# Recommendation tower: nine tables by one-hot sums instead of eight, with the work after them in another order

**Trace summary.** One profiled execution on the slowest core, in us unless ns is written; L12 is line 12 of the kernel. 1 busy time (PEld: TensorE's weight loads), 2 busy tenths in 40 slices (PEclk: granted clock), 3 DMA queues, 4 the chain that ended last, 5 costly groups with the idle time before them and its releaser, 6 DMA issues.

```text
span 126.3 us, 2429 instructions
## 1 busy us (share of the span) xinstructions
PE 109.1 (86%) x946; PEld 89.8 (71%) x946; DVE 77.9 (62%) x145; ACT 75.3 (60%) x125; POOL 78.0 (62%) x80
## 2 busy tenths in 40 slices
PE   5998999999989997918627999799999896996992
PEld 5875766888768885809607988588897684876971
DVE  5279709999789949292579666532409933068241
ACT  7699269995999694083596179406038933365010
POOL 3878878888778878778778777787777710000000
PEclk9999999999999999999985599999999999999999
DMA  2999999988399121211212221211222110000000
GB/s 56 261 236 252 252 252 224 237 223 211 101 219 278 56 52 35 61 47 47 60 44 52 57 57 52 57 47 42 62 53 56 48 35 0 5 5 0 0 0 1
DMA packets 7415, 12.10 MB, mean 96 GB/s; under 512 B 2742, under 2 KB 3510, under 8 KB 7405
## 3 DMA queue, kind: packets, MB, share of 16 engines
q1 hardware_dynamic: 5101, 7.23, 23.1%
q0 software_dynamic: 2304, 4.72, 14.8%
HBM read 11.95 MB, written 0.00 MB: 95 GB/s over the span
## 4 chain that ended last, share of the span: by engine, by line
PE 70%; DVE 15%; issue 8%; ACT 5%; POOL 0%; POOLq 0%; DVEq 0%
PE gram L388 15%; DVE dots L687 7%; PE gram L353 6%; PE gram L355 5%; PE layer L402 4%; PE layer L398 4%; PE layer L399 4%; PE turned L370 4%; PE h_turned L326 3%; PE layer L353 3%; PE h_turned L355 3%; PE layer L355 3%; PE h_turned L353 3%; PE gram L334 2%; ACT feat_even L544 2%
## 5 line engine op out<-in xcount | busy, mean ns | idle before, releaser
L318 POOL DMA_INDIRECT rows<-in_tbl,ids_all x72 | 77.1, 1071 | 22.8 <-issue 21.3
L668 DVE TENSOR_SCALAR onehot<-hot_ids_all,row_no 125x1024 fp32r<-125x1024 f32 x30 | 20.7, 745 | 0.1
L687 DVE COPY dots<-gram 27x224 f32<-27x224 f32 (+1 forms) x32 | 11.7, 367 | 14.1 <-PE gram L388 13.7
L559 ACT COPY dots<-gram 27x224 f32<-27x224 f32 (+1 forms) x32 | 10.9, 339 | 9.3 <-PE gram L388 8.9
L653 DVE TENSOR_TENSOR hot_lo<-hot_rows,hot_hi 125x1280 fp32r<-125x1280 f32 (+1 forms) x8 | 11.3, 1413 | 7.1 <-ACT hot_hi L516 7.1
L370 PE MATMUL turned<-ident,rows 128*128 128x128 f32 x72 | 11.1, 277 | 3.3 <-DVE hot_rows L678 3.3
L353 PE MATMUL gram<-onehot,hot_hi 125*128 125x512 f32 x28 | 12.4, 444 | 0.9 <-DVE onehot L668 0.9
L370 PEld LDWEIGHTS turned<-ident,rows 128*128 128x128 f32 x72 | 8.9, 142 | 5.6 <-issue 3.5
L388 PE MATMUL gram<-hot_rows 128*64 128x54 f32 x256 | 10.7, 257 | 2.4 <-DVE hot_rows L678 2.2
L388 PEld LDWEIGHTS gram<-hot_rows 128*64 128x64 f32 x256 | 10.2, 172 | 3.2 <-issue 3.2
L355 PE MATMUL gram<-onehot,hot_lo 125*128 125x512 f32 x28 | 11.9, 425 | 0.0
(11 more groups left out here) (119 smaller groups left out, 213.5 us busy)
## 6 DMA issues: line engine op xcount, KB each, us to landing
hot_rows<-in_tbl SPq DMA_DIRECT2D x12, 280.0 KB
rows<-in_tbl,ids_all POOLq DMA_INDIRECT x72, 2.6
hot_rows<-in_tbl SPq DMA_DIRECT2D x4, 224.0 KB
w_dense<-in_W_top SPq DMA_DIRECT2D x2, 256.0 KB, 4.6
w_mid<-in_W_top SPq DMA_DIRECT2D x1, 512.0 KB, 6.7
hot_rows<-in_tbl SPq DMA_DIRECT2D x12, 32.5 KB
dense_rows<-in_r_dense_features SPq DMA_DIRECT2D x1, 256.0 KB, 5.8
b_all<-in_b_top SPq DMA_DIRECT2D x1, 128.0 KB, 4.4
```

The source lines that it names most:

```text
L318: pool.indirect_dma_start(rows[:, GROUP * j + i, :], None, tables[f], bass.IndirectOffsetOnAxis(ap=ids_all[:, t, f:f + 1], axis=0)).then_i ...
L559: last = nc.scalar.copy(dots_block(s, r), gram_block(s, r))
L668: nc.vector.tensor_scalar(onehot[0:HOT_P, n % ONES], hot_ids_all[:, 2 * p:2 * p + 2, :], row_no[:, LAYOUTS.index(BLOCKS[p]), col:col + 1], ...
L687: last = nc.vector.tensor_copy(dots_block(s, r), gram_block(s, r))
```

**Starting point.**

- median of 3 executions: 126.48 us (126.09 to 127.65)
- the profiled execution's own time: 128.08 us
- its span: 126.3 us
- TensorE matmul busy: 109.1 us (86%), x946
- TensorE weight load busy: 89.8 us (71%)
- VectorE busy: 77.9 us (62%)
- ScalarE busy: 75.3 us (60%)
- GpSimd busy: 78.0 us (62%), of it 77.1 in 72 gathers
- chain that ended last: PE 70%, DVE 15%, issue 8%, ACT 5%

**Reference program.**

```python
def _L0_rec_ref(dense_features, sparse_features):
    combined = jnp.concatenate([dense_features[:, None, :], sparse_features], axis=1)   # 27 vectors
    interactions = jnp.einsum('bnd,bmd->bnm', combined, combined)
    interactions_flat = interactions[:, _TRIU_I, _TRIU_J]                               # 351 dot products
    return jnp.concatenate([dense_features, interactions_flat], axis=1)
e = jnp.stack([tbl_0[ids[:, 0]], ..., tbl_25[ids[:, 25]]], axis=1)
z = _L0_rec_ref(r_dense_features, e)
h = jnp.concatenate([z, r_dense_features], axis=1)
h = jnp.maximum(h @ W_top1 + b_top1, 0.0)     # 607 x 512
h = jnp.maximum(h @ W_top2 + b_top2, 0.0)     # 512 x 256
y = h @ W_top3                                # 256 x 1
```

**Change tried.** Table 18 (1,250 rows) is no longer gathered but is a ninth hot table. It makes a "pair" with itself: its first five blocks of each partition in one half of a chunk, its last five in the other, both summed into one PSUM bank, with the second half's ids less 5; that is one more chunk of five blocks. The first pair is cut in three chunks of 2, 3 and 3 blocks instead of two of 4. A group of gathered tables has three members instead of four, so a tile has 17 gathers instead of 18. The gathered groups go through a ring of six slots instead of one slot for each of the five groups. VectorE makes the first one-hot of a chunk ahead of the low parts, and TensorE waits for the low parts only after the first block's two high matmuls. Eight warm-up transposes stand in front instead of sixteen. On TensorE all four transposes (1,0) to (1,3) come in or right after the hot phase; the dense part of first layer 0 is ahead of dot(1), dot(2) ahead of first layer 1, first layer 2 right after second layer 0. The dense part of the last tile and second layer 2 come ahead of the wait for the last dot products, and the first half of the last layers' turn and second-layer product stand inside the second half's steps. Copies on ScalarE and VectorE are reordered to suit, and some tiles share memory.

```diff
-HOT_PAIRS = [(5, 10), (19, 20), (21, 22), (23, 24)]
-HOT_TABLES = [f for pair in HOT_PAIRS for f in pair]
+HOT_PAIRS = [(5, 10), (18, 18), (19, 20), (21, 22), (23, 24)]
+HOT_TABLES = sorted({f for pair in HOT_PAIRS for f in pair})
 HOT = len(HOT_TABLES)
 PAIRS = len(HOT_PAIRS)
 HOT_P = 125
-BLOCKS = [8, 10, 10, 10]
-LAYOUTS = sorted(set(BLOCKS))
-MAX_BLOCKS = max(BLOCKS)
-HALF_BLOCKS = MAX_BLOCKS // 2
-CHUNKS = 2 * PAIRS
+BLOCKS = [8, 5, 10, 10, 10]
+TABLE_BLOCKS = [8, 10, 10, 10, 10]
+LAYOUTS = sorted(set(TABLE_BLOCKS))
+MAX_BLOCKS = max(TABLE_BLOCKS)
+CHUNKS = [(0, 0, 2), (0, 2, 5), (0, 5, 8), (1, 0, 5)] + [(p, a, a + 5) for p in range(2, PAIRS) for a in (0, 5)]
+CHUNK_BLOCKS = 5
+FIRST_CHUNK = [[q for q, c in enumerate(CHUNKS) if c[0] == p][0] for p in range(PAIRS)] + [len(CHUNKS)]
 HOT_CUT = 112
 RING = 4
 ONES = 4
 
...
 GROUPS = len(MEMBERS)
-GATHERED = [f for group in MEMBERS for f in group]
+ROW_SLOTS = 6
 EVENS, ODDS = (GROUPS + 1) // 2, GROUPS // 2
-WARM_UP = [16, 12]
-DENSE_AFTER = 1
-TURN_AFTER = {2: [(0, 0)], 3: [(0, 1)], 4: [(0, 2)], 5: [(0, 3)], 6: [(0, 4)], 7: [(1, 0), (1, 1)]}
+WARM_UP = [8, 12]
+DENSE_AFTER = 2
+SPREAD_AFTER = {1: 2, 3: 3, 5: 4}
+TURN_AFTER = {2: [(0, 0)], 3: [(0, 1)], 4: [(0, 2)], 5: [(0, 3)], 6: [(0, 4)], 7: [(1, 0)], 8: [(1, 1)], 9: [(1, 2), (1, 3)]}
...
-TURNS_IN = [{1: (2, 0), 4: (2, 1)}, {0: (2, 2), 4: (2, 3), 6: (2, 4)}, {0: (3, 0), 2: (3, 1), 4: (3, 2), 6: (3, 3)}]
+TURNS_IN = [{0: (2, 0), 1: (2, 1), 4: (2, 2), 5: (2, 3), 6: (2, 4)}, {0: (3, 0), 3: (3, 1)}, {0: (3, 2), 6: (3, 3)}]
...
-        hot_sum = [[gram[:, 2, :], gram[:, 3, :]],
-                   [layer[:, :], h1_turned[:, :, :].rearrange("p k b -> p (k b)")]]
+        hot_sum = [[layer[:, :], h1_turned[:, :, :].rearrange("p k b -> p (k b)")],
+                   [gram[:, 2, :], gram[:, 3, :]]]
...
+                    skip = BLOCKS[p] * h if single(p) else 0
                     for part in (slice(0, HOT_CUT), slice(HOT_CUT, HOT_P)):
-                        sp.dma_start(hot_rows[part, q % RING, h, 0:b - a, :], table[part, a:b, :]).then_inc(
+                        sp.dma_start(hot_rows[part, q % RING, h, 0:b - a, :], table[part, skip + a:skip + b, :]).then_inc(
                             hot_loaded[q], 16)
...
@@ -312,12 +342,13 @@
             pool.wait_ge(ids_loaded, 16)
             for t in range(TILES):
                 for j in range(GROUPS):
-                    if t > 0:
-                        pool.wait_ge(turned_done, GROUPS * (t - 1) + j + 1)
+                    n = GROUPS * t + j
+                    if n >= ROW_SLOTS:
+                        pool.wait_ge(turned_done, n - ROW_SLOTS + 1)
                     for i, f in enumerate(MEMBERS[j]):
-                        pool.indirect_dma_start(rows[:, GROUP * j + i, :], None, tables[f],
+                        pool.indirect_dma_start(rows[:, n % ROW_SLOTS, i, :], None, tables[f],
                                                 bass.IndirectOffsetOnAxis(ap=ids_all[:, t, f:f + 1], axis=0)
-                                                ).then_inc(gathered[j], 16)
...
                 pe.wait_ge(hi_ready, q + 1)
-                pe.wait_ge(lo_ready, q + 1)
-                for c in range(blocks):
-                    if c < blocks - 1:
+                for c in range(b - a):
+                    if c < vec_blocks(q):
                         n = vec_to(q, c)
                         ones = onehot[0:HOT_P, n % ONES]
                         pe.wait_ge(onehot_ready, n + 1)
                     else:
                         ones = onehot_act[q % 2]
-                        pe.wait_ge(onehot_act_ready, q + 1)
+                        pe.wait_ge(onehot_act_ready, q)
                     for h in range(2):
-                        nc.tensor.matmul(hot_sum[p % 2][h], hot_hi[q % 2][:, h, c, :], ones[:, h, :],
-                                         start=q % 2 == 0 and c == 0, stop=False)
-                        last = nc.tensor.matmul(hot_sum[p % 2][h], hot_lo[q % 2][:, h, c, :], ones[:, h, :], start=False,
-                                                stop=q % 2 == 1 and c == blocks - 1)
+                        nc.tensor.matmul(hot_sum[p % 2][0 if single(p) else h], hot_hi[q % 2][:, h, c, :], ones[:, h, :],
+                                         start=a + c == 0 and not (single(p) and h == 1), stop=False)
+                    if c == 0:
+                        pe.wait_ge(lo_ready, q + 1)
+                    for h in range(2):
+                        last = nc.tensor.matmul(hot_sum[p % 2][0 if single(p) else h], hot_lo[q % 2][:, h, c, :],
+                                                ones[:, h, :], start=False,
+                                                stop=a + c == BLOCKS[p] - 1 and not (single(p) and h == 0))
                     last.then_inc(onehot_used, 1)
 
             def turn(t, j):
 
-                pe.wait_ge(gathered[j], 16 * len(MEMBERS[j]) * (t + 1))
...
-            def first_layer(t):
+                part = len(PARTS) * t + [a <= k < b for a, b in PARTS].index(True) + 1
+                hi, lo = dots_hi[t % 2][:, k, :], dots_lo[t % 2][:, k, :]
+                pe.wait_ge(dots_hi_ready, part)
+                nc.tensor.matmul(out, hi, w_dots_hi[:, k, cols], start=False, stop=False)
+                if t == 0:
+                    pe.wait_ge(w_lo_ready, k + 1)
+                nc.tensor.matmul(out, hi, w_dots_lo[:, k, cols], start=False, stop=False)
+                pe.wait_ge(dots_lo_ready, part)
+                return nc.tensor.matmul(out, lo, w_dots_hi[:, k, cols], start=False, stop=k == STEPS - 1)
+            def first_layer(t, dense_done=False):
                 if t > 0:
                     pe.wait_ge(h1_ready, t)
-                first_layer_dense(t)
+                if not dense_done:
+                    first_layer_dense(t)
                 for k in range(STEPS):
...
             def last_layers():
 
                 t, half = TILES - 1, H1 // 2
-                pe.wait_ge(dots_vec, TILES)
...
+                nc.tensor.matmul(last_layer2, ones_row[:, :], b2_all[0:1, :], start=True, stop=False)
+                for k in range(LAST_SIDE):
                     for h, out in enumerate(last_halves):
+                        first_layer_dots(t, k, out, slice(half * h, half * (h + 1)))
+                for h, out in enumerate(last_halves):
+                    for k in range(LAST_SIDE, STEPS):
                         last = first_layer_dots(t, k, out, slice(half * h, half * (h + 1)))
-                        if k == STEPS - 1:
-                            last.then_inc(last_half_done, 1)
-                nc.tensor.matmul(last_layer2, ones_row[:, :], b2_all[0:1, :], start=True, stop=False)
-                for k in range(K2):
-                    if k % (K2 // 2) == 0:
-                        pe.wait_ge(last_half_ready, 1 + k // (K2 // 2))
-                    nc.tensor.transpose(last_turned[k], h1[:, P * k:P * (k + 1)], ident[:, :]).then_inc(
-                        (last_turned_act, last_turned_vec)[k % 2], 1)
-                for k in range(K2):
-                    pe.wait_ge((last_h1T_act, last_h1T_vec)[k % 2], 1 + k // 2)
-                    last = nc.tensor.matmul(last_layer2, h1T[:, k, :], w_mid[:, k, :], start=False, stop=k == K2 - 1)
-                last.then_inc(last_sum_done, 1)
+                        if h == 1 and k == 3:
+                            last_turn(0)
+                        if h == 1 and k == 5:
+                            last_second(0)
+                    last.then_inc(last_half_done, 1)
+                last_turn(1)
+                last_second(1).then_inc(last_sum_done, 1)
 
             pe.wait_ge(ident_ready, 1)
             warm_up(WARM_UP[0])
@@ -466,76 +515,79 @@
             spread_ids(0)
...
                     last.then_inc(dense_turned, 1)
                 for t, j in TURN_AFTER.get(q, []):
                     turn(t, j)
-            dot(0)
-            turn(1, 2)
-            turn(1, 3)
+            dot_inputs(0)
+            dot_banks(0, 0, GRAM_BANKS)
             turn(1, 4)
-            dot(1)
             pe.wait_ge(hotT_ready, PAIRS)
             pe.wait_ge(dense_lo_ready, 1)
             pe.wait_ge(dsum_lo_ready, 1)
-            pe.wait_ge(w_lo_ready, STEPS)
-            first_layer(0)
+            first_layer_dense(0)
+            dot_inputs(1)
+            dot_banks(1, 0, GRAM_BANKS)
+            first_layer(0, dense_done=True)
             pe.wait_ge(wmid_loaded, 16)
             pe.wait_ge(ones_made, 1)
             pe.wait_ge(small_loaded, 16 * 3)
+            dot_inputs(2)
+            dot_banks(2, 0, GRAM_BANKS // 2)
+            turn_h1(0)
+            dot_banks(2, GRAM_BANKS // 2, GRAM_BANKS)
             first_layer(1)
             second_layer(0)
-            dot(2)
+            first_layer(2)
             second_layer(1)
-            first_layer(2)
             turn(3, 4)
-            dot(3)
-            second_layer(2)
+            dot_inputs(3)
```

(208 more changed lines are left out.)

156 lines of the change are left out of this document (70 added, 86 removed).

**Effect.** New time over old: 1.0398, so slower.

The changed kernel takes 131.71 us (median of 4, 131.19 to 133.14) against 126.91 us before (median of 4): ratio 1.0398, 95% interval 1.0281 to 1.0514. It is slower by about 4%, where 124.6 us was forecast. The profiled execution took 133.14 us, its span is 131.0 us. It is the slowest of the four: its mean granted clock was 0.948, while the two at 131.2 us had 0.974.

The account below looks back on a forecast made before the run. TensorE was taken to bound the kernel, its matmuls filling 109.1 of 126.3 us. The terms 3.1 - 1.0 - 2.6 - 1.4 sum to -1.9 us, from 126.5 to 124.6 us, range 121.8 to 127.6.

Parts of the forecast that it names:

- The hot phase grows by the work added on TensorE and ends near 57 us, so dot(0) starts 3.1 us later: Start to dot(0): hot phase ends near 57 us instead of 53.7, dot(0) starts near 60.3 instead of 57.13, plus 3.1 us.
- The size of the table's own cost, 4.6 us of matmuls, and 3 us of copies behind it: Hot phase: the ninth table's 20 matmuls of 0.23 us add 4.6 us; the same 3 us of copies precede dot(0).
- 3.6 us come back between the grams: From dot(0) to dot(3): minus 1.0 us for dense passes moved and minus 2.6 us for filling the wait after dot(2).
- the 4.4 us after dot(2) that were to be filled: Wait from 94.6 us, to be filled by first layer 1; less new turns and copies, counted as minus 2.6 us.
- The gathers are not the bound: Gathers are issued by about 102 us, dot(3) starts at 106.44; four fewer, 4 x 1.07 us, give the end nothing by themselves.
- The tail gives 1.4 us: After dot(3): dense passes and second layer 2 under copies, 0.7 us; half the last turn and product among last steps, 0.7.
- The way to the other side: Hot phase: VectorE and ScalarE pace the extra chunk with new holes, and a lower clock lasts; 129 us; slower by over 2%, 0.12.
- The clock: Part of the 129 us case: the lower clock after the hole ahead of dot(1), 0.77 before, lasts into first layer 0.

**Why the prediction was wrong.**

A gain was forecast, 124.6 us after 126.5, and the kernel took 131.71 us beside 126.91 us. The main cause of the loss is that ScalarE's cast of first-layer weights waits, three times and 7.4 us in all, for loads that have not landed, with the next table chunk's high parts behind it. With those casts two chunks later, and nothing else changed, dot(0) started 5.4 us sooner (56.16 instead of 61.60), and the ratio to the kernel before fell from 1.0398 to 1.0171 (about 2.9 us). The second cause is the order of ScalarE's copies ahead of dot(2). With tile 2's hot features copied first the ratio was 1.0269, dot(2) following dot(1) after 13.4 us instead of 15.7; with both edits it was 1.0024 (0.9963 to 1.0085), at 126.3 us.

Point by point:

- **The hot phase grows by the work added on TensorE and ends near 57 us, so dot(0) starts 3.1 us later.** It ended at 60.8 us, and dot(0) started 4.5 us later. This is the step that failed: the sum adds matmuls and puts new waits at nothing, as if the new chunk order fed TensorE without holes. The first pair became three chunks of 2, 3 and 3 blocks, but the first weight cast kept its chunk number, 3, and that chunk now ends after 13 blocks of a pair instead of 18. The cast was reached at 19.8 us, when the load landed only at 22.2; before, it had stood at 25.8 and waited for nothing. I priced the instructions that the diff adds and did not ask when the loads that they wait for would land. The Trainium skill (PSUM — Partial Sum Buffer, "Engine vs sequencer instructions") states that the queue of ScalarE is strictly first in, first out; the trace agrees, with the weight casts at 22.2, 29.6 and 36.5 us and the table casts only behind them, at 22.8, 30.1 and 37.0 us.
- **The size of the table's own cost, 4.6 us of matmuls, and 3 us of copies behind it.** With the waits gone the hot matmuls ended at 55.4 us, sooner than the 57 that were forecast, and dot(0) started at 56.16 us, a microsecond sooner than before, not 3.1 later. Of the 3 us between the last hot matmul and dot(0), counted as fixed, 0.8 us was left, taken up by transposes, because most of ScalarE's copies for tile 0 run under the last chunk. The table does cost time in the hot phase: with eight tables and both edits the hot matmuls ended 2.6 us sooner still (52.6 against 55.2), though dot(0) was no sooner (56.2), since there the copies came after them again.
- **3.6 us come back between the grams.** They did not: 49.3 us became 49.8. With dot(2) moved ahead of the first layer of tile 1, only the first layer of tile 0 is left between dot(1) and dot(2), and ScalarE's copies for tile 2 don't fit under it: dot(2) waited for them 2.2 us, after ScalarE had stood idle for 7.3 us, up to 79.2, at a copy that needed a transpose. I had counted the wait that goes and not the deadline that moves forward. With tile 2's hot features copied first the same stretch took 46.0 us, 3.3 less than before, so the size was nearly right once the copies were in order. Its price was still misread: of the 4.4 us after dot(2) that were to be filled, TensorE had stood only 0.66 us in the kernel before and worked in the rest. How the 3.3 us split into less waiting and cheaper work was not tested.

```profile
98.08 0.50 PE L398 MATMUL layer<-w_dots_hi,dots_hi 128*128 128x512 f32 x1 [0.45 <-ACT dots_hi L568]
99.02 0.50 PE L402 MATMUL layer<-w_dots_hi,dots_lo 128*128 128x512 f32 x1 [0.21 <-DVE dots_lo L693]
```

- **The gathers are not the bound.** True of the kernel before, and of the changed kernel, where other waits hide them. With both edits TensorE stood 2.6 us for gathered rows. With eight tables and both edits, three more gathers up to dot(2), it stood 4.5 us, and the kernel took 128.8 us against 126.3. Of the 2.3 us between these two traces 1.2 lie between dot(1) and dot(2), and 1.1 are the first half of dot(2), which ran slower after the longer wait. So gathering less did give something, contrary to the forecast, but only once the other waits were gone.
- **The tail gives 1.4 us.** It gave 0.2. The last dense passes did go under the copies (0.8 us), and what follows the last layer's steps shrank by 0.7 us. But the half turn and the half second layer were put among those steps, where TensorE is busy, and cost 0.25 and 0.86 us there, more than they took off the end.
- **The way to the other side.** It was given as new holes in the hot phase, paced by VectorE and ScalarE, together with a lower clock, at 129 us. The holes came, but through ScalarE's waits for loads, not through VectorE's load of work; VectorE itself stood 10.0 us waiting for ScalarE's high parts (7.1 us before, 4.7 with the weight casts later).
- **The clock.** It was not the cause. After TensorE had stood 0.5 and 0.8 us, up to 24.1 and 25.6 us, the granted clock was 0.79 from 24 to 32 us, and six matmuls came every 0.43 us instead of 0.23, the lower of its two levels (1.2 GHz): about 1.2 us. But with tile 2's hot features first, and the same weight waits, it was 1.00 throughout that stretch, and dot(0) started at 62.34 us, no sooner. It is dearer at dot(2): there the first half took 3.41 us after a wait of 2.20 us and 2.08 us with that wait down to 0.44.

What stays open: whether the rest of the forecast gain could be had. The kernel with both edits equals the kernel before, and it is held by the gathers at dot(2); the old order of the grams with nine tables was not tried.

**What to carry to other kernels.**

When a change cuts work into finer or more chunks, look at everything that is tied to a chunk's number: a load that lands in time for chunk 3 may be late when chunk 3 comes 6 us sooner, as here, and in an engine's stream one early consumer of a late load holds all that stands behind it. When a stage is moved ahead, list its inputs on every engine and when each is ready; the wait that disappears behind the stage can come back in front of it. And a resource that "is not the bound" should be checked against the new deadline, not the old one.

**What the runs showed of the hardware that was not expected.**

While the DMA engines were full or nearly so (share 0.89 to 1.06 in the windows from 16 to 40 us), small loads waited as long as large ones. A weight load of a few tens of KB, which TensorE's feeding did not need yet, was 17.09 us from issue to landing in the chain of the changed kernel; a table load in the chain of the kernel with the later weight casts was 16.81 us.

```profile
19.39 17.09 DMA w_dots<-in_W_top
```
